# Scores of two attention layers on four 32-row groups of TensorE, in place of float32r hi/lo stacks

### What is the reference?

```
def reference(x, adj, ...):                       # x (8, 1024, 128) f32, adj (1024, 1024) int32
    x = _layernorm(x + _L0_gnn_ref(x, adj, ...), axis=-1)
    x = _layernorm(x + _L1_gnn_ref(x, adj, ...), axis=-1)

# layer 0: 4 heads of 32, a softmax in each chunk of 128 keys, the chunks' contexts added
scores = jnp.einsum('bhnd,bhjcd->bhnjc', q, kc) / jnp.sqrt(Dh)
scores = jnp.clip(scores, -10.0, 10.0)
scores = jnp.where(mask == 0, -10.0, scores)
attn = jax.nn.softmax(scores, axis=-1)
ctx = jnp.einsum('bhnjc,bhjcd->bhnd', attn, vc)
out = layernorm(ctx @ Wo.T + bo + x) * gamma + beta

# layer 1: 4 heads of 32, one softmax over all 1024 keys
scores = jnp.einsum('bhnd,bhmd->bhnm', q, k) / jnp.sqrt(HD)
scores = jnp.where(adj == 0, -jnp.inf, scores)
out = (softmax(scores) @ v) @ wo.T + bo
```

### What does the change do?

Plain float32 queries and keys replace the stacks. A head's 32 features are 32 rows of the array, and its score is a matmul with a contraction of 32; the four matmuls of a group stand on four row groups and write four banks. In layer 0 a group is two units (four heads). In layer 1 it is two units too: two heads by two halves of the keys, the keys' second half held in a copy turned by two heads ("y"), so that the four matmuls fall on different rows. The stack building, the copies through DRAM and the placing matrices are gone. The eight PSUM banks are laid out anew: three pairs for layer 0 scores and one bank each for sums and mix; four banks for layer 1 scores and two for turned halves. The inputs are packed anew, with the loads after the first waiting for pack_a. The ring has 12 places in layer 1. The last half of layer 0's output is gathered in PSUM with its residual by a matmul. The layer 1 loops are ordered anew.

```diff
 # TensorE
+            def score0(g):
+                half, kt = g // T, g % T
+                for h in range(HEADS):
+                    rows = slice(HD * h, HD * (h + 1))
+                    mm = pe.matmul(bank[:, 2 * slot0(2 * g + h // 2) + h % 2, :], k0_t[rows, kt * P:(kt + 1) * P],
+                                   q0_t[rows, half * HALF:(half + 1) * HALF], start=True, stop=True)
+                mm.then_inc(l0_scored, 1)
...
+            def score1(g):
+                qt = g // 2
+                for c, w in enumerate("xy"):
+                    for i in range(2):
+                        h = 2 * (g % 2) + i
+                        r = (h + 2 * c) % HEADS
+                        rows = slice(HD * r, HD * (r + 1))
+                        mm = pe.matmul(bank[:, 2 * i + c, :], q1_t[w][rows, qt * P:(qt + 1) * P], k1_t[w][rows, :],
+                                       start=True, stop=True)
                 mm.then_inc(l1_scored, 1)
 
             def turn(u):
-
                 pe.wait_ge(l1_exped, u + 1)
                 for c in range(2):
                     if u == 0:
-                        pe.wait_ge(taken["dve"], taken_by("V1.1" if c else "K1.1h1"))
+
+                        pe.wait_ge(taken["dve"], taken_by("V1.1" if c == 0 else "V1.0"))
                     else:
                         pe.wait_ge(l1_copied[c], u)
                     for t in range(HT):
-                        mm = pe.transpose(small[:, c, t * P:(t + 1) * P],
+                        mm = pe.transpose(bank[:, TURN + c, t * P:(t + 1) * P],
                                           stage[:, u % STAGE, (HT * c + t) * P:(HT * c + t + 1) * P], ident[:, :])
                     mm.then_inc(l1_turned, 1)
...
+            for p in range(PAIRS):
+                g = p + 2
+                if g < PAIRS:
+
+                    pe.wait_ge(l0_clipped, 2 * g if 2 * g == SPARE else 2 * g - 1)
...
+                    score0(g)
+                pair(p)
...
-            for s in range(UNITS + 3):
-                if s < UNITS:
-                    score1(s)
...
-                if 3 <= s < UNITS + 3:
-                    turn(s - 3)
-                if 8 <= s < UNITS - 1 and s % 4 < 3:
-                    mix(s // 4 - 2, s % 4)
...
+            for g in range(PAIRS + 3):
+                if g < PAIRS:
+                    if g:
+                        pe.wait_ge(l1_masked, 2 * g)
+                    if g == T:
+                        pe.wait_ge(taken["act"], taken_by("Q1y.1"))
+                    score1(g)
+                if g == 1:
+                    project("Q1x.1")
+                if g == 3:
+                    pe.wait_ge(taken["act"], taken_by("Q1x.1"))
+                    project("Q1y.1")
+                if 1 <= g <= PAIRS:
+                    turn(2 * g - 2)
+                    turn(2 * g - 1)
+                if g >= 3 and g < PAIRS + 1:
+                    mix((g - 3) // 2, (HT * ((g - 3) % 2), HT * ((g - 3) % 2 + 1)))
 # VectorE, layer 1
             for s in range(UNITS + 2):
                 if s < UNITS:
                     mask_max(s)
...
-                if s >= 2 and on_dve(s - 2):
-                    copy_turned(s - 2)
+                if s >= 3 and s % 2 == 1:
+                    for u in (s - 3, s - 2):
+                        if on_dve(u):
+                            copy_turned(u)
 # ScalarE, layer 1
-            for s in range(UNITS + 1):
+            for s in range(UNITS + 3):
                 if s < UNITS:
                     exp1(s)
...
-                if s >= 1:
-                    copy_turned(s - 1, 0)
-                    if not on_dve(s - 1):
-                        copy_turned(s - 1, 1)
+                if s >= 3 and s % 2 == 1:
+                    for u in (s - 3, s - 2):
+                        copy_turned(u, 0)
+                        if not on_dve(u):
+                            copy_turned(u, 1)
```

More of the change, by code:

```diff
@@ L27 @@
 HD = P // HEADS
-RING = 8
+RING0 = 8
+RING1 = 12
 STAGE = 4
@@ L31 @@
 PAIRS = UNITS // 2
-GROUP = UNITS // 2
 CLIP = 10.0
@@ L95, in taken_by, with place0, slot0 @@
     return sum(e == FILLS[n][2] for _, _, e in FILLS[:n + 1])
[L98 to L106, removed]
+def place0(u):
+    return u if u < SPARE else u + 1
+def slot0(u):
+    return place0(u) % 3
 def build(nc):
@@ L171, in build @@
         rstd = sb("rstd", [P, NORMS, HT])
[L173 to L179, removed]
+        x_t0 = [a_in[:, A_X:A_X + HALF], b_in[:, B_X:B_X + HALF]]
+        b_col = {w: a_in[:, A_B + i:A_B + i + 1] for i, w in enumerate(BIASES)}
+        w_t = {"K0": a_in[:, A_K:A_K + P], "Q0": a_in[:, A_Q:A_Q + P],
+               "V0": b_in[:, B_W:B_W + P], "O0": b_in[:, B_W + P:B_W + 2 * P]}
+        w_t.update({w: c_in[:, i * P:(i + 1) * P] for i, w in enumerate(C_WEIGHTS)})
+        v0_row = b_in[:, B_W + 2 * P:B_W + 3 * P]
         def row_of(row):
@@ L205, in cols_of, with group_of, norm_at, stats_by @@
             return slice(tiles[0] % HT * P, ((tiles[1] - 1) % HT + 1) * P)
-        a_loaded, places_loaded, b_loaded, c_loaded, x_loaded = (sem(f"{n}_loaded") for n in ("a", "places", "b", "c", "x"))
-        adj_t_loaded = [sem(f"adj_t_loaded{i}") for i in range(3)]
+        def group_of(qt):
+            return sum(qt >= tiles[1] for tiles in GROUPS)
+        def norm_at(layer, part, which):
+            return 2 * part + which if layer == 0 else 4 + part
+        def stats_by(n):
+            return HT * min(n + 1, 4) + (GROUPS[n - 4][1] if n >= 4 else 0)
+        def on_dve(u):
+            return u % 4 != 3 or u == UNITS - 1
+        a_loaded, b_loaded, c_loaded, x_loaded = (sem(f"{n}_loaded") for n in "abcx")
+        adj_t_loaded = [sem(f"adj_t_loaded{i}") for i in range(4)]
         adj_loaded = sem("adj_loaded")
-        parts_kept = {n: sem(f"parts_kept_{n}") for n in STACKED}
-        stacked = {n: sem(f"stacked_{n}") for n in STACKED}
         stored = sem("stored")
[L215 to L218, removed]
+        zeros_made, consts_made = sem("zeros_made"), sem("consts_made")
+        q_bias_scaled = sem("q_bias_scaled")
         clip_made, bias_made = sem("clip_made"), sem("bias_made")
         filled = sem("filled")
-        high_made, low_made = sem("high_made"), sem("low_made")
         taken = {"dve": sem("dve_took"), "act": sem("act_took")}
@@ L258, in _ @@
             sp.dma_start(a_in[:, :], pack_a).then_inc(a_loaded, DMA)
-            sp.dma_start(places_in, places).then_inc(places_loaded, DMA)
-            sp.dma_start(x_t[:, 0:HALF], pack_b[:, B_X:B_X + HALF]).then_inc(b_loaded, DMA)
-            sp.dma_start(b_in[:, :], pack_b[:, B_W:B_COLS]).then_inc(b_loaded, DMA)
+            sp.wait_ge(a_loaded, DMA)
+            sp.dma_start(b_in[:, :], pack_b).then_inc(b_loaded, DMA)
+            sp.wait_ge(adj_t_loaded[1], DMA)
+            sp.dma_start(x_tok[:, :, :], x_view).then_inc(x_loaded, DMA)
             sp.dma_start(c_in[:, :], pack_c).then_inc(c_loaded, DMA)
[L264 to L286, removed]
             for group, tiles in enumerate(GROUPS):
@@ L314, in project @@
             def project(name):
-                w, layer, half = name[0], int(name[1]), int(name[3])
-                bank_free(name)
-                if w == "V":
+                w, half = name.split(".")[0], int(name[-1])
+                layer = int(w[1])
+                if w[0] == "V":
                     for t in range(HT):
                         mm = pe.matmul(bank_of(name)[:, t * P:(t + 1) * P], x_of(layer, half)[:, t * P:(t + 1) * P],
-                                       w_t[f"V{layer}"], start=True, stop=True)
+                                       w_t[w], start=True, stop=True)
@@ new lines, in pair @@
+            def pair(p):
+                kt = p % T
+                pe.wait_ge(l0_exped, 2 * p + 2)
+                for what in range(2):
+                    if p == 0:
+                        pe.wait_ge(taken["act"], taken_by("Q0.1" if what else "K0.1"))
+                    elif what == 0:
+                        pe.wait_ge(l0_logged, p)
+                    else:
+                        pe.wait_ge(l0_scaled, p)
+                    for h in range(HEADS):
+                        u = 2 * p + h // 2
+                        weights = v_tok[0][:, kt, HD * h:HD * (h + 1)] if what else ones[:, :]
+                        mm = pe.matmul(bank[HD * h:HD * (h + 1), MIX0 if what else SUMS, :], weights,
+                                       ring[:, u % RING0, (h % 2) * HALF:(h % 2 + 1) * HALF], start=True, stop=True)
+                    mm.then_inc(l0_mixed if what else l0_summed, 1)
@@ new lines, in project_out, with residual_terms @@
+            def project_out(layer, part):
+                name = f"O{layer}.{part}"
+                tiles = tiles_of(layer, part)
+                half = tiles[0] // HT
+                for t in range(tiles[0] % HT, tiles[0] % HT + tiles[1] - tiles[0]):
```

(162 more changed lines are left out.)

406 lines of the change are left out of this document (121 added, 285 removed).

### What does the profiler show before the change?

One profiled execution on the slowest core, in us unless ns is written; L12 is line 12 of the kernel. 1 busy time (PEld: TensorE's weight loads), 2 busy tenths in 40 slices (PEclk: granted clock), 3 DMA queues, 4 the chain that ended last, 5 costly groups with the idle time before them and its releaser, 6 DMA issues.

```text
span 187.4 us, 3518 instructions; the slowest of 8 cores (184.0 to 187.4 us)
## 1 busy us (share of the span) xinstructions
PE 157.6 (84%) x1318; PEld 93.6 (50%) x1318; DVE 142.3 (76%) x264; ACT 127.8 (68%) x211; POOL 40.8 (22%) x43
## 2 busy tenths in 40 slices
PE   7639986099999996989757978899999999999980
PEld 2327522023332422327533735677777777867660
DVE  1616897068999899965986599987979779598664
ACT  2433459129899787994753279989898898789721
POOL 7000000022484817980522000000002000001410
PEclk9996999759999999999996699999999999999997
DMA  5999965962089900000000001650000000000021
GB/s 151 176 211 200 181 169 92 250 171 54 2 119 148 177 8 0 0 3 0 0 0 2 0 0 44 179 118 3 3 0 0 5 0 3 2 3 0 3 56 56
DMA packets 8576, 12.15 MB, mean 65 GB/s; under 512 B 496, under 2 KB 4720, under 8 KB 8560
## 3 DMA queue, kind: packets, MB, share of 16 engines
q1 hardware_dynamic: 5424, 7.74, 16.3%
q0 software_dynamic: 3136, 4.19, 15.0%
HBM read 14.03 MB, written 2.10 MB: 86 GB/s over the span
## 4 chain that ended last, share of the span: by engine, by line
PE 53%; DVE 17%; DMA 13%; issue 8%; ACT 7%; SPq 1%; DVEq 0%; ACTq 0%; POOLq 0%
PE small L436 12%; PE small L406 10%; PE score L423 8%; PE score L384 7%; PE small L458 7%; DMA clip_mask<-adj_t 6%; DMA parts_K<-k_lo 4%; DVE stage L626 3%; DMA k_stack<-parts_K 3%; PE small L356 3%; PE small L330 2%; PE small L320 2%; ACT ring L911 2%; DVE y L688 2%; DVE stage L727 2%
## 5 line engine op out<-in xcount | busy, mean ns | idle before, releaser
L626 DVE SCALAR_TENSOR_TENSOR stage<-score,clip_mask 128x1024 f32<-128x1024 f32 x32 | 38.5, 1215 | 10.7 <-issue 6.2
L727 DVE CUSTOM_DVE_ANT_0 stage<-score,bias_mask 128x1024 f32<-128x1024 f32 x32 | 38.6, 1215 | 1.5 <-PE score L423 1.4
L932 ACT ACTIVATE stage<-stage,row_max 128x1024 f32<-128x1024 f32 x32 | 36.8, 1149 | 3.7 <-DVE row_max L727 3.3
L911 ACT ACTIVATE ring<-stage 128x1024 f32<-128x1024 f32 x32 | 33.6, 1049 | 2.2 <-DVE stage L626 2.2
L436 PE MATMUL small<-ident,stage 128*128 128x128 f32 x256 | 34.1, 275 | 1.1 <-ACT ring L942 0.6
L384 PE MATMUL score<-q_stack,k_stack 128*128 128x512 f32 x64 | 23.4, 465 | 12.9 <-DMA k_stack<-parts_K 5.8
L436 PEld LDWEIGHTS small<-ident,stage 128*128 128x128 f32 x256 | 28.9, 140 | 7.7 <-issue 3.0
L1042 POOL TENSOR_TENSOR ctx_t<-ctx_t,scaled 128x512 f32<-128x512 f32 x12 | 15.4, 1284 | 51.8 <-DVE scaled L641 51.8
L942 ACT ACTIVATE ring<-small 128x512 f32<-128x512 f32 x39 | 22.5, 594 | 5.9 <-PE small L436 5.2
L423 PE MATMUL score<-k_stack,q_stack 128*128 128x512 f32 x64 | 23.8, 454 | 2.8 <-DVE row_max L727 1.4
L384 PEld LDWEIGHTS score<-q_stack,k_stack 128*128 128x128 f32 x64 | 10.7, 200 | 29.7 <-issue 18.6
(11 more groups left out here) (115 smaller groups left out, 182.0 us busy)
## 6 DMA issues: line engine op xcount, KB each, us to landing
q_stack<-parts_Q SPq DMA_DIRECT2D x8, 256.0 KB, 4.4
bias_mask<-adj POOLq DMA_DIRECT2D x1, 2048.0 KB, 16.9
clip_mask<-adj_t POOLq DMA_DIRECT2D x1, 1024.0 KB, 26.1
k_stack<-parts_K SPq DMA_DIRECT2D x4, 256.0 KB, 5.3
c_in<-pack_c SPq DMA_DIRECT2D x1, 834.0 KB, 12.0
clip_mask<-adj_t POOLq DMA_DIRECT2D x1, 768.0 KB, 19.7
x_tok<-x SPq DMA_DIRECT2D x1, 512.0 KB, 21.7
parts_Q<-q_hi SPq DMA_DIRECT2D x2, 256.0 KB, 4.1
```

The costliest lines, as they stand in the source:

```text
L626: dve.scalar_tensor_tensor(out=stage[:, u % STAGE, :].rearrange("p (h n) -> p h n", h=2), in0=score[:, u % 2, :].rearrange("p (h n) -> p h ...
L727: dve.tensor_tensor_reduce(out=stage[:, u % STAGE, :], in0=score[:, u % 2, :], in1=bias_mask[:, u // HEADS, :], scale=-1.0, scalar=3e38, o ...
L911: act.activation(ring[:, u % RING, :], stage[:, u % STAGE, :], ACT.Exp, scale=EXP_SCALE0)\
L932: act.activation(stage[:, u % STAGE, :], stage[:, u % STAGE, :], ACT.Exp, bias=row_max[:, u:u + 1], scale=-1.0, accum_out=row_sum[:, u:u + ...
```

### What were the times without the change?

| what | value |
|---|---|
| time, median of 3 runs | 188.35 us (188.27 to 190.07) |
| span of the profiled execution, slowest core | 187.4 us (cores 184.0 to 187.4) |
| busy PE, DVE, ACT, POOL | 84%, 76%, 68%, 22% |
| first layer 0 score on the chain that ended last | 14.49 us |
| first layer 1 score on that chain | 105.72 us |
| clip_mask's first DMA on that chain | 1.25 us, for 12.04 us |
| parts_K out, k_stack back on that chain | 22.58 us for 6.80 us, 30.70 us for 6.21 us |
| VectorE busy from 50 to 70 us | 19.13 of 20.00 us |
| TensorE busy from 120 to 140 and 140 to 160 us | 19.76 and 19.78 of 20.00 us |

### Faster or slower?

Slower: a run takes 45.5% more time than it did.

The changed kernel takes 275.73 us (273.4 to 276.02, 5 runs) against 189.59 us of the kernel before, run beside it: 1.4549 times as long, 95% interval 1.4463 to 1.4635. The span of the profiled execution went from 187.4 to 271.6 us, with no overlap of the two kernels' times. In some executions the cores of one die run longer at a lower granted clock, and the ratios and intervals leave these out. The forecast had the direction and the loop that causes it, but at 230 us (216 to 246) it was 46 us too low.

A forecast was written before the change was run, and what follows sets the result against it. The prediction took layer 1 to be bound by a tied loop of 7.6 us per two units: 98 + 15 x 7.6 = 212, less 2, plus 16.5 gives 226.5, plus 4 for slow matmuls. It predicted 230 us, 216 to 246.

The forecast's parts named there:

- the loop that causes it: Layer 1: a turn needs ScalarE's copy, made only after the new scores' masks and exponential; next score stands behind that turn.
- 0.3 us of handovers to 7.6 us a round: Layer 1, two units: score 0.92, masks 2.43, exponential 1.15, copy 0.60, turn 1.05, half mix 1.19; 7.3 plus handovers.
- The term of 4 us for slow matmuls: Added to the total for partly slow matmuls, as TensorE would idle over 3 us in every layer 1 group.
- an earlier idle stretch: Stretch in the old profile of TensorE idling over 3 us, right after which the clock stood at 0.50, 1.2 GHz.
- 112 forecast for it: Layer 1 loop, first to last score: 15 x 7.6 us, less 2 for first groups without a mix.
- Forecast 98 us: First layer 1 score, put at 98 us instead of 105.7, without stacks at the seam.
- The first part: Layer 0 starts some 4 us sooner and loses the wait for the stacks, 13 us on the chain.
- tied closer: Layer 0 loop of clip, scale, mix, score: near 4 us a pair where VectorE alone needs 3.1; gives much back.
- The 4 us or so expected of building no stacks there: Seam between the layers: no stacks there, counted within the first layer 1 score at 98 us instead of 105.7.
- the 16.5 us from the last score to the end: Tail after the last layer 1 score, taken over unchanged from the kernel before.
- Forecast 0.92 us for four matmuls on four row groups: Layer 1 scores: four float32 matmuls on row groups cost what four on column groups cost, 1.85 / 2.
- The forecast's way to the other side: Copy doesn't wait for the new exponential: layer 1 TensorE-bound, about 4 us a group, near 176 us; over 1% faster: 0.06.

### Why the prediction had the cause and missed the size

**The main cause, shown.** The change makes TensorE turn units 2g-2 and 2g-1 right behind the scores of units 2g and 2g+1, while VectorE and ScalarE copy a turned unit only after both masks and both exponentials of those new scores. As the turned halves have one set of banks, the second turn waits for that copy, and half a mix and the next scores stand behind it in TensorE's order. So scores, two masks, an exponential, a copy, a turn and a mix run one after the other: a round of two units takes 10.2 us where it took 4.2. With only the copies moved forward in the changed kernel (VectorE's between the two new masks, ScalarE's ahead of the new exponentials), it took 203.0 us instead of 275.73. With only the tied order put into the old kernel, that kernel took 235.8 us instead of 188.44, by one run. The new scores aren't slow in themselves: with the copies moved, a group's scores took 1.07 us at full clock. But the order is dearer with them, 73 us against 47, and why was read from the traces only: with the scores of two units issued as one group, TensorE has only one turn left to run under their masks, where the old kernel also ran part of a mix.

**The length of a round, right at full clock.** The forecast added rows of the old trace and 0.3 us of handovers to 7.6 us a round. With TensorE's pauses filled with matmuls of zeros in five rounds, the clock stayed at 1.00 and a round took 7.7 us. That it came so near is in part luck: the scores took 1.07 us and not 0.92, half a mix 1.01 us and not 1.19, and the two misses cancel.

**The clock, the step that failed.** The term of 4 us for slow matmuls was mis-sized: about 27 us stand in its place. The forecast saw that TensorE would idle over 3 us in each round and that an earlier idle stretch had left the clock at 0.50, and still added only 4 us for the whole loop, "for partly slow matmuls". It should have asked in which part of the round the slow clock would lie. (The stretch that it pointed to was two waits, 2.65 and 0.69 us, with a turn between them.) In the trace after, the clock falls in a pause of mostly 3.3 to 3.7 us or right behind it, and the work that follows runs at 0.50: in 12 of 15 rounds the turn behind the pause takes 1.94 us instead of 1.06, half a mix mostly takes 1.87 instead of 1.01, the scores about 1.9 instead of 1.07. Over the rounds that were also run with the pause filled, that adds 2.5 us to each (10.2 against 7.7). The loop from first to last score took 143.1 us against 112 forecast for it, 31 us more, where the term held 4; as a round at full clock is as long as forecast, nearly all of the 31 is put down to the clock. The Trainium skill, "TensorE: Matmul & The Clock Gate", section "HAM oscillation — how this bites in real kernels", tells of a loop whose wait in every pass drops the clock, so that every pass starts cold. This trace agrees for the turn in 12 of the 15 rounds, as in the one where TensorE stands still from 158.5 to 161.9 us and the turn behind it runs at 0.50, and here the wait is for ScalarE's copy.

**The start of layer 1, missed by 6 us.** Forecast 98 us, measured 104.4 (101.7 to 105.2 on the eight cores). The first part was right: layer 0 began 5.8 us sooner, and its loop, freed from the wait for the stacks but tied closer, took as long as before (64.3 us from first to last score against 63.7), which left a lead of 5.2 us. The stretch between the layers ate it. The last pair of layer 0 stood in TensorE's order behind a turn that waits for GpSimd's normalisation, and its sums started at 83.43 us, in the old kernel at 83.36:

```profile
83.36 1.92 PE small L406 x16
```

With that turn moved behind the pair this stretch, from the last layer 0 score to the first of layer 1, shrank from 31.4 to 27.9 us (27.1 before the change). The 4 us or so expected of building no stacks there didn't come either. From the last pair's sums to the turn of the second half both kernels take 15.5 us (83.43 to 98.87, and 83.36 to 98.88): the part up to the second normalisation's first statistics grew from 6.0 to 9.3 us, and the normalisation shrank from 9.5 to 6.15. From that turn to the first score there are 5.5 us (98.87 to 104.42) where there were 6.4 (98.88 to 105.3). One projection of 2.08 us stands there where two of 3.78 us together stood, all at a clock of 0.50 (2.08 us is 1.02 at full clock), but the turn ahead of it takes 1.15 us instead of 0.66.

**The end, mis-sized by 8 us.** The forecast kept the 16.5 us from the last score to the end. It took 24.1, as one more tied round at the slow clock lies in it: the turn 1.94 us at 253.97, half a mix 1.87, the last turn 1.89. With the copies moved forward in the changed kernel it was 17.7 us (185.4 to 203.1).

**The cost of the scores, nearly right.** Forecast 0.92 us for four matmuls on four row groups, by analogy with four column groups; measured 1.07 at full clock, against 2 x 0.66 = 1.32 for the old four. The scores do get cheaper, by 0.25 us a round, against the 6 us that the order and its clock add.

**The sum.** Forecast 98 + 112 + 16.5 + 4 = 230.5; measured in the profiled span 104.4 + 143.1 + 24.1 = 271.6. The 41 us between are 6.4 of the start, 31 - 4 = 27 of the clock and the loop, and 7.6 of the end.

**Left open.** The forecast's way to the other side, that the copy wouldn't wait (a round near 4 us, 176 us in all), is not what the program does: TensorE's turns waited 17.9 of 50 us for ScalarE's copies. Nor would 176 us have followed: with the copies moved forward the kernel still took 203.0 us, 1.08 times the old one. Its round is 5.0 us and not 4.2, and its chain still passes through VectorE's copy (0.61 us) that stands between two masks. A turn that trails the scores by a full round wasn't tried.

### What carries over to other kernels?

Before merging steps into larger groups, write down for each engine what its next instruction waits for, and look for a path that comes back to its start within one round: if it does, the round costs the sum of all engines on it, whatever their busy shares are. A buffer that is emptied should be emptied ahead of the next round's work on the same engine, not behind it; that one move was worth 73 us here. And when such a path leaves TensorE idle, price the matmuls that follow the pause at the slow clock, one by one, not as a small surcharge on the total.

### What did the runs show of the hardware?

- **Work can pay for itself through the clock.** In the rounds where the pause held twelve bf16 matmuls of zeros, a round fell from 10.2 to 7.7 us. Without them the clock fell in or right behind each pause (2.3 to 3.7 us) and stood at 0.50 through most of the turn and the half mix that follow.
- **The length of a pause doesn't tell the clock behind it.** In the old kernel with the tied order, TensorE waited 2.33 us up to 161.35 us, and the clock was 1.00 in the windows from 160 to 200 us. In the changed kernel it waited 2.31 us up to 133.38 us, and the clock was 0.50 behind it. What sets the two apart is not shown.
- **Four row groups do run together in float32.** Four matmuls with 32 rows and 512 columns (the scores, L300) took 1.07 us at full clock, where a single one with 128 rows and 512 columns (a projection, L237) took 0.86. No run timed one 32-row matmul alone; with the projection in its place, an estimate is 4 x 0.86 / 1.07 = 3.2 times the rate. The Trainium skill, "TensorE: Matmul & The Clock Gate", section "Measured speedup vs the span model", has 3.07 times for four row tiles with 32 rows and 512 columns. The estimate from these two rows is near it. The two rows, from the chain of the changed kernel and from that of the kernel with the copies moved forward:

```profile
90.93 0.86 PE bank L237 x2
```

```profile
169.94 1.07 PE bank L300 x8
```
